# A two-layer graph network over a dense 8192 x 8192 adjacency: the first sweep's per-chunk steps stand behind other slabs

## What was changed

In chunks 2 to 7 of the first sweep, VectorE's add of the previous chunk's output (`first_output`) stands behind slab 9 instead of 7. The eight row statistics (`x1_stats`), in one piece behind slab 8 before, stand in two halves behind slabs 10 and 11, with the variance behind 11. The later steps move back by one to three slabs, and ScalarE normalises four blocks of 128 columns behind each of slabs 14 and 15 instead of two behind each of 12 to 15. At the end of the last chunk the add comes one slab earlier, the statistics stand in three pieces, and the steps after them one or two slabs later.

```diff
+LATE_STATS = {7: range(0, 3), 9: range(3, 6), 10: range(6, SLABS)}
...
# ScalarE, steps_after
-                        if slab == 10:
+                        if slab == 13:
                             deviation(ln1_unit(c - 1), range(SLABS))
-                        if 12 <= slab <= 15:
-                            norm_x1(c - 1, range(2 * slab - 24, 2 * slab - 22))
+                        if 14 <= slab <= 15:
+                            norm_x1(c - 1, HALF_CHUNK[slab - 14])
...
-                        if late == 9:
+                        if late == 11:
                             deviation(ln1_unit(c), range(SLABS))
-                        if 11 <= late <= 14:
-                            norm_x1(c, range(2 * late - 22, 2 * late - 20))
+                        if 12 <= late <= 15:
+                            norm_x1(c, range(2 * late - 24, 2 * late - 22))
...
# VectorE, steps_after
-                        if slab == 7:
+                        if slab == 9:
                             first_output(c - 1)
-                        if slab == 8:
-                            x1_stats(c - 1, range(SLABS))
+                        if slab == 10:
+                            x1_stats(c - 1, HALF_CHUNK[0])
+                        if slab == 11:
+                            x1_stats(c - 1, HALF_CHUNK[1])
                             variance(ln1_unit(c - 1), range(SLABS))
-                        if slab == 11:
+                        if slab == 13:
                             row_shift(ln1_unit(c - 1), range(SLABS))
-                        if slab == 12:
+                        if slab == 14:
                             base_plus_x(c)
-                        if slab == 14:
+                        if slab == 15:
                             dve.wait_ge(base_has_x, c)
                             plus_bias(base[:, chunk_cols(c)], 0).then_inc(base_ready, 1)
...
-                        if late == 7:
+                        if late == 6:
                             first_output(c)
-                        if late == 8:
-                            x1_stats(c, range(SLABS))
+                        if late in LATE_STATS:
+                            x1_stats(c, LATE_STATS[late])
+                        if late == 10:
                             variance(ln1_unit(c), range(SLABS))
-                        if late == 10:
+                        if late == 11:
                             row_shift(ln1_unit(c), range(SLABS))
```

## What the kernel has to compute

```python
# x: (8192, 128), adj: (8192, 8192), all float32
h = maximum(layernorm(x), 0)                       # per row, eps 1e-5, no scale or shift
x = x + h @ W_self.T + (adj @ h) @ W_neigh.T + b   # first layer; x is "x1" from here on
h = maximum(layernorm(x), 0)
h = relu(adj @ (h @ W1) + b1)                      # second layer, two products with adj
h = relu(adj @ (h @ W2) + b2)
return x + h
```

## The kernel as it stood

| | |
|---|---|
| median of 3 runs | 2209.52 us (2209.31 to 2209.58) |
| profiled execution | 2209.47 us, span 2207.7 us |
| TensorE matmul busy | 2172.8 us, 98% |
| VectorE busy | 1665.9 us, 75% |
| ScalarE busy | 1419.1 us, 64% |
| chain that ended last | TensorE 87%, VectorE 6%, ScalarE 4%, issue 2%, DMA 1% |

### One profiled run, no edit

One profiled execution on the slowest core, in us unless ns is written; L12 is line 12 of the kernel. 1 busy time (PEld: TensorE's weight loads), 2 busy tenths in 40 slices (PEclk: granted clock), 3 DMA queues, 4 the chain that ended last, 5 costly groups with the idle time before them and its releaser, 6 DMA issues.

```text
span 2207.7 us, 27659 instructions
## 1 busy us (share of the span) xinstructions
PE 2172.8 (98%) x9792; PEld 1790.8 (81%) x9792; DVE 1665.9 (75%) x1750; ACT 1419.1 (64%) x1559; POOL 18.4 (1%) x40
## 2 busy tenths in 40 slices
PE   7999999999999999999999999999999999999999
PEld 5777888888888888888788888888888888888887
DVE  7888878787676665775886868686777768677698
ACT  8977767676565564564765656565565656556575
POOL 0000000000000000000000000000000000000000
PEclk9999999999999999999999999999999999999999
DMA  8887888776666565665876767676777767778795
GB/s 333 301 303 297 318 305 312 266 290 254 265 261 240 204 250 196 228 261 202 295 287 239 289 242 289 240 294 235 273 269 262 267 236 293 264 289 304 288 354 205
DMA packets 84256, 596.10 MB, mean 270 GB/s; under 512 B 9360, under 2 KB 9360, under 8 KB 13520
## 3 DMA queue, kind: packets, MB, share of 16 engines
q1 hardware_dynamic: 79488, 575.70, 70.3%
q0 software_dynamic: 4688, 19.34, 2.4%
HBM read 586.61 MB, written 8.39 MB: 270 GB/s over the span
## 4 chain that ended last, share of the span: by engine, by line
PE 87%; DVE 6%; ACT 4%; issue 2%; DMA 1%; SPq 0%; DVEq 0%; ACTq 0%
PE lead_acc L800 45%; PE side_acc L800 26%; PE work_ps L800 13%; DVE a_rest L581 3%; ACT a_high L429 2%; PE work_ps L752 2%; ACT h_all L391 1%; DVE g_rest L585 1%; DMA a_ring<-in_adj_t 1%; DVE stats L525 1%; DVE x_buf L574 0%; DVE mean_var L534 0%; ACT h_all L410 0%; PE side_acc L752 0%; ACT g_high L435 0%
## 5 line engine op out<-in xcount | busy, mean ns | idle before, releaser
L581 DVE TENSOR_TENSOR a_rest<-a_ring,a_high 128x1024 fp32r<-128x1024 f32 x1096 | 1316.3, 1221 | 516.8 <-ACT a_high L429 505.9
L429 ACT ACTIVATE a_high<-a_ring 128x1024 fp32r<-128x1024 f32 x1096 | 1150.6, 1057 | 717.1 <-PE side_acc L800 599.6
L800 PE MATMUL lead_acc<-a_high,g_high 128*128 128x512 f32 x1744 | 546.7, 395 | 27.0 <-DVE g_rest L585 20.5
L800 PE MATMUL lead_acc<-a_rest,g_high 128*128 128x512 f32 x1744 | 538.5, 390 | 0.0
L800 PE MATMUL lead_acc<-a_high,g_rest 128*128 128x512 f32 x1744 | 538.1, 390 | 0.0
L800 PEld LDWEIGHTS lead_acc<-a_high,g_high 128*128 128x128 f32 x1744 | 321.6, 188 | 107.6 <-issue 21.3
L800 PEld LDWEIGHTS lead_acc<-a_rest,g_high 128*128 128x128 f32 x1744 | 327.9, 188 | 69.1
L800 PEld LDWEIGHTS lead_acc<-a_high,g_rest 128*128 128x128 f32 x1744 | 327.9, 188 | 69.0
L800 PE MATMUL side_acc<-a_high,g_high 128*128 128x512 f32 x896 | 276.8, 390 | 2.7 <-DVE a_rest L581 1.7
L800 PE MATMUL side_acc<-a_rest,g_high 128*128 128x512 f32 x896 | 276.0, 389 | 0.0
L800 PE MATMUL side_acc<-a_high,g_rest 128*128 128x512 f32 x896 | 275.9, 389 | 0.0
(11 more groups left out here) (50 smaller groups left out, 443.1 us busy)
## 6 DMA issues: line engine op xcount, KB each, us to landing
a_ring<-in_adj_t SPq DMA_DIRECT2D x548, 1024.0 KB, 4.9
x_rows<-x_buf POOLq DMA_DIRECT2D x8, 512.0 KB, 5.3
h_all<-in_adj_t POOLq DMA_DIRECT2D x4, 1024.0 KB, 5.8
part<-in_x_rows POOLq DMA_DIRECT2D x7, 512.0 KB, 6.4
out_rows<-o_buf POOLq DMA_DIRECT2D x7, 512.0 KB, 4.5
h_all<-x_rows POOLq DMA_DIRECT2D x6, 512.0 KB, 3.6
part<-in_x_rows SPq DMA_DIRECT2D x2, 256.0 KB, 3.1
out_rows<-o_buf SPq DMA_DIRECT2D x2, 256.0 KB, 2.0
```

Of the source, the lines that this page charges most:

```text
L429: nc.scalar.activation(a_high[:, u % DEPTH], slab_of(blk, u), ACT.Copy).then_inc(high_ready, 1)
L581: rest = nc.vector.tensor_tensor(a_rest[:, u % DEPTH], slab_of(blk, u), a_high[:, u % DEPTH].bitcast(F32), ALU.subtract)
L800: mm = nc.tensor.matmul(acc[:, cols(half)], w[:, g, u], a[:, u % DEPTH, cols(half)], start=opens and u == 0 and (w, a) == (g_high, a_high) ...
```

## A guess before measuring

TensorE, busy 98% of the span, was taken to bound the first sweep from its third chunk on. Gains of 5.9 + 1.0 less about 0.4 made 6.5 us: 2203.0 us predicted, range 2201.0 to 2205.2.

## Measured

The kernel after takes 2199.77 us (median of 6 runs, 2198.98 to 2200.98) against 2209.51 us before (2209.28 to 2209.97). The profiled execution took 2199.09 us, 10.4 us less than the profiled one before.

A forecast was written before the change was run, and what follows sets the result against it.

The forecast's parts named there:

- All six stalls would go: Opening of each of chunks 2 to 7, slabs 8 and 9: TensorE's waits behind VectorE's lump disappear, 5.9 us.
- Each stall is worth 0.98 us, 5.9 in all: Opening of chunk 3: slab 9 starts at 370.29 instead of 369.31, 0.98 us late; six such openings, 5.9 us.
- Chunk 2 hands 0.4 us back to a wait for a transfer: Chunk 2's following lead blocks wait for a transfer, so its own 1 us may be lost; about 0.4 us deducted.
- 1 us back at the seam into the second sweep: End of first sweep: add fills VectorE's idle time, statistics spread, ScalarE ends one slab later; 1 of some 4 us back.
- The way to a slower kernel, four blocks normalised at once on ScalarE: Behind slabs 14 and 15, about 1.74 us each, starving the next lead block in six chunks: 2213 us; slower 0.02.

## Review

### Why the time fell, and why the prediction fell short

**The main cause.** At the opening of each of the chunks 2 to 7, VectorE's add of the previous chunk's output and its row statistics stood ahead of the subtractions for slabs 8 and 9, at the end of a block where a slab lasts 1.36 us on TensorE, not much more than VectorE's subtraction of 1.22 us for one. Moved behind slabs 9 to 11, where a slab lasts 2.72 us, they cost TensorE nothing. With this part of the change alone the kernel took 2201.8 us, 7.5 of the 9.7 us. With only the part at the end of the last chunk it took 2207.7 us, 1.6 of them.

**All six stalls would go: right.** In the kernel after TensorE waits for nothing from 240 to 1050 us; with the openings left as before it waited twelve times in the same stretch.

**Each stall is worth 0.98 us, 5.9 in all: too small.** This is the step that failed first: the stalls were found, and their term of the sum was mis-sized. Each measured 1.29 us, 7.7 in all, counted from one application of the weights (once per chunk) to the next, which takes in everything: chunk 3 shrank from 122.77 to 121.48 us. The forecast counted from the shown end of slab 3's matmuls, 361.15, to the start of slab 9's, and stopped there. The timeline of the kernel before has the starts of slabs 4, 8 and 9, and of slab 9's second six matmuls:

```profile
360.97 0.62 PE L800 MATMUL lead_acc<-a_high,g_high 128*128 128x512 f32 x2
...
367.04 0.70 PE L800 MATMUL lead_acc<-a_high,g_high 128*128 128x512 f32 x2 [0.47 <-DVE g_rest L585]
...
370.29 0.73 PE L800 MATMUL lead_acc<-a_high,g_high 128*128 128x512 f32 x2 [0.25 <-DVE a_rest L581]
...
371.78 0.61 PE L800 MATMUL side_acc<-a_high,g_high 128*128 128x512 f32 x2
```

The stall is two waits, 0.47 us before slab 8, behind the add, and 0.25 us before slab 9, behind the statistics. Slab 4 starts at 360.97, 0.18 us ahead of the end shown for slab 3. From start to start slabs 4 to 8 last 8.16 us in the kernel after (359.22 to 367.38), which would bring slab 9 at 369.13 here: it came 1.16 us late. Its first six matmuls then took 1.49 us from start to start (370.29 to 371.78; 1.65 to the end shown) where they take 1.36 in the stream, and these 0.13 us belong to the stall too: 1.16 + 0.13 = 1.29. In a run with the statistics in halves but the add still at its old place, one wait of 0.47 us per chunk was left, and the chunk took 0.75 us longer. One 512-column matmul is shown as 0.39 us long, while six follow one another in 1.36 us, 0.23 each, so an idle time shown behind a matmul leaves out some 0.16 us of the delay. This agrees with the Trainium skill (TensorE: Matmul & The Clock Gate, Step-by-step: what each phase is for), by which the draining of one matmul overlaps the filling of the next in an unbroken stream. Why the first six matmuls behind a wait take 0.13 us longer stays open.

**Chunk 2 hands 0.4 us back to a wait for a transfer: wrong.** The chunk gained 1.83 us in the profiled pair, and took 110.61 us with the change, with no wait for a transfer on its chain. The transfer wait of the profiled execution before, worth 0.54 us, is not tied to the change: with only the end of the last chunk changed, chunk 2's opening was as before and it took 359.07 - 247.17 = 111.90 us, which is 1.29 more than with the whole change, with no such wait.

**1 us back at the seam into the second sweep: too small.** It was 1.7 us. The forecast took ScalarE's normalisation, which now ends one slab later, to give most of the gain back. ScalarE begins its conversion (the rounding to `a_high`) for late slab 12 at 11.99 us behind the application of the weights instead of 14.28, 2.29 earlier, and TensorE begins the second sweep 1.70 earlier, so the later end gave back 0.6 us only; before the second sweep's first slab TensorE waits 0.75 us now and waited 0.17 before. Moving the add alone gained 0.82 us, spreading the steps behind it alone 0.56, both together 1.68.

**The way to a slower kernel, four blocks normalised at once on ScalarE: did not come.** The four took 1.65 us in one piece, about as priced, but in front of them ScalarE had been idle for 1.53 and 0.66 us, and TensorE never waited for what stood behind. ScalarE's timeline in chunk 3 of the kernel after:

```profile
373.08 1.06 ACT L432 ACTIVATE a_high<-a_ring 128x1024 fp32r<-128x1024 f32 x1 [1.53 <-PE side_acc L806]
374.80 1.65 ACT L394 ACTIVATE h_all<-x_buf,shift,inv 128x128 f32<-128x128 f32 x4 [0.66 <-DVE shift L548]
```

**Size of the pieces.** With all statistics and the variance in one lump of 2.2 us behind slab 10 the kernel took 2200.18 us, the time of the change within its spread, and chunk 3 took the same 121.48 us. With small pieces at the old place it took 2204.3 us. So the place brings all the gain of the openings. At the bad place the smaller pieces, with the steps behind them standing later, bring 0.54 of 1.29 us per opening; at the good one the pieces bring nothing.

The terms corrected are 7.7 + 1.7 = 9.4 us for the forecast 6.5; the remaining 0.3 us lies inside the 2.0 us by which the runs of the kernel after differ.

### What to carry to other kernels

Extra work on an engine that prepares operands belongs behind the steps in which its consumer is slowest, and behind the operand that is needed next, not ahead of it; with that place right, cutting it into pieces may add nothing. Price a stall by the distance between two fixed points of the consumer on either side of it, not by the idle time shown: 0.47 us of idle time cost 0.75 here. The Trainium skill (Perfetto Trace Analysis, Identifying the Most-Contended Engine) warns that TensorE's busy share is a poor measure of how near it is to its best; here the busy time fell by 4.4 us (2172.8 to 2168.4) of the 10.4 that the execution lost, although the same matmuls ran.

### What was not expected of the hardware

The first load of the adjacency took 8.19 us in the profiled execution before and between 8.28 and 9.86 in those of the seven kernels with the change or a part of it, and everything behind it, up to the first application of the weights, moved by as much to within 0.05 us. The chain of the run with only the end of the last chunk changed:

```profile
1.67 9.86 DMA a_ring<-in_adj_t
...
140.59 1.78 PE work_ps L756 x16
```

The chain of the kernel after:

```profile
1.67 8.28 DMA a_ring<-in_adj_t
...
139.01 1.78 PE work_ps L758 x16
```

The load took 1.58 us longer, and the point behind it comes 1.58 us later. A difference of up to 1.7 us between two single traces can be this load alone, so stretches were compared, not ends.
